# Loading layer 2's first two tiles ahead of time, into buffers that layer 1 has finished with

## The chip, the cores and the metric

The kernel runs on one core of a Trainium2 chip. The metric is the device time of one execution in microseconds (us), lower is better. Five engines work side by side and signal each other through semaphores: TensorE (PE, matrix products, with its weight loads shown as PEld), VectorE (DVE), ScalarE (ACT), GpSimd (POOL), and SyncE (SP), which here issues nearly all DMA transfers between HBM and the on-chip buffers.

## The reference

Two graph layers over 2048 nodes with 512 features and a dense 2048 x 2048 adjacency matrix, cut to what matters:

```python
h = relu(layernorm(x))
q = quantise(relu(quantise(h) @ quantise(weight)))        # small whole numbers
x = x + scale * (adj @ q)                                 # "layer 1" of the kernel
h = relu(layernorm(x))
S = (adj + adj.T) * 0.5 + eye                             # symmetrised
dinv = sum(S, axis=1) ** -0.5
x = x + adj @ (dinv[:, None] * S * dinv[None, :] @ h)     # "layer 2": S product, "layer 3": adj product
```

## The kernel before

There are three products with a 2048 x 2048 matrix, called layers 1, 2 and 3. Each is cut into chunks of output tiles of 128 rows: `CHUNKS` lists chunks 0 to 2 (6, 5 and 5 tiles, layer 1), 3 and 4 (8 tiles each, layer 2), 5 and 6 (layer 3). A chunk runs over 16 steps k = 0 to 15, one for each tile of 128 source rows. A step goes through four engines:

- SP (`load_step`) loads a tile of the transposed adjacency into slot k % 4 of the ring `stage_t` and, in layers 1 and 2, a tile of the adjacency itself into the same slot of `stage_a`. Before it writes a slot it waits until `split_lo` four steps earlier has read it, and for `stage_a` in layer 1 also until ScalarE has summed its rows (`rows_summed`).
- ACT (`split_hi`) writes the upper part of the tile as fp32r into `w_hi[k % 2]`, once TensorE is done with the step two before; in layer 1 it also sums the `stage_a` tile (`sum_rows`), for the degrees.
- DVE (`split_lo`) writes what is left over into `w_lo[k % 2]`.
- PE (`step`) multiplies: two products for each output tile in layer 1, three in layer 2.

In layer 2 the tile has first to be symmetrised: `symmetrise` (DVE) adds `stage_a` onto `stage_t` and then twice the identity onto one 128 x 128 block. For k = 1 of chunk 3 GpSimd does this (`symmetrise_early`), and DVE passes its signal on (`pass_symmetrised`).

Every engine runs its instructions strictly in the order in which the program lists them, and a wait holds up all that stands behind it on that engine. Around the border of chunk 2 and chunk 3 the order on DVE is written out by hand: `split_lo` of step 13 of chunk 2; `inverse_roots(2)`, `scale_z` and `split_z(0, 2)`, which prepare layer 2's moving operand; `split_lo` of step 14; `symmetrise(3, 0, 0)`; `split_lo` of step 15; then chunk 3. GpSimd runs `root_degrees(2)`, which needs degrees that DVE makes ahead of step 13, and right behind it `symmetrise_early`. SP has one list of loads, chunk after chunk, step after step.

The buffers `wgt`, `wgt_q` and `sup` are used while chunk 0 runs, for the quantised weights and the small product, and by nothing after it.

Of the kernel before, what the change touches and what calls it, by code (L numbers as in the profile page):

```python
# [45 lines left out]
def quantised_gnn_block(nc, x, adj, adj_t, weight, scalars, out):  # L46
# [3 lines left out]
    QT = T // 4  # L50
    HALF = KC // 2
    WIDE = max(n for _, n in CHUNKS) * P
    EDGE = WIDE // 2
# [4 lines left out]
    adj_rows = adj.rearrange("(t p) i -> t p i", p=P)  # L58
    adj_t_rows = adj_t.rearrange("(t p) i -> t p i", p=P)

    with ExitStack() as ctx:
# [3 lines left out]
        def sem(name):  # L65
            return ctx.enter_context(nc.semaphore(name))
# [5 lines left out]
        stage_t = sb("stage_t", [P, RING, WIDE])  # L72
        stage_a = sb("stage_a", [P, RING, WIDE])
        w_hi = sb("w_hi", [P, 2, WIDE], F32R)
        w_lo = sb("w_lo", [P, 2, WIDE], F32R)
        wgt = sb("wgt", [P, KC, D])
# [67 lines left out]

        hi_ready, lo_ready, weights_used = sem("hi_ready"), sem("lo_ready"), sem("weights_used")
        hi_first, lo_first = sem("hi_first"), sem("lo_first")
        lo_early = sem("lo_early")
        rows_summed = sem("rows_summed")
        sym_added, sym_ready = sem("sym_added"), sem("sym_ready")
# [16 lines left out]

        def u_pair(k):
            return k

        def z_pair(k):  # L170
            return T // 2 + k
# [8 lines left out]
        @block.sync  # L180
        def _(sp):
            def load_x(n, j):

                if not isinstance(n, int) or n > 0:
                    sp.wait_ge(x_loaded[j], 16 * n)
                sp.dma_start(x_sb[:, 4 * n + j, :], x_rows[4 * n + j]).then_inc(x_loaded[j], 16)

            def load_step(c, n, j):

                first, tiles = CHUNKS[c]  # L190
                cols = slice(first * P, (first + tiles) * P)
                g = T * c + 4 * n + j
                a_cols = cols
                if LAYER[c] == 1:
                    a_first, a_tiles = SUMMED[c]
                    a_cols = slice(a_first * P, (a_first + a_tiles) * P)
                reused = c > 0 or not isinstance(n, int) or n > 0
                after_sums = LAYER[c] == 1 or (c == 3 and isinstance(n, int))

                def load_t():  # L200
                    if reused:

                        sp.wait_ge(lo_ready, g - RING + 1)
# [24 lines left out]
            for j in range(4):  # L228
                load_x(2, j)
            load_x(3, 0)  # L230
            load_x(3, 1)
            load_step(0, 1, 0)
            load_x(3, 2)
            load_step(0, 1, 1)
            load_x(3, 3)
            load_step(0, 1, 2)
            load_step(0, 1, 3)
            with sp.Fori(2, QT) as n:
                for j in range(4):
                    load_step(0, n, j)  # L240
            for c in range(1, len(CHUNKS)):
                for j in range(4 if c == 3 else 0):
                    load_step(c, 0, j)
                with sp.Fori(1 if c == 3 else 0, QT) as n:
                    for j in range(4):
                        load_step(c, n, j)
            with sp.Fori(0, T // 2) as t:
                store(sp, t, stored)
            for t in range(T // 2, T, 2):
                store(sp, t, stored)  # L250
            sp.wait_ge(stored, 16 * (T // 2 + T // 4))
# [3 lines left out]
        def _(pool):  # L255
# [61 lines left out]

            def symmetrise_early():

                pool.wait_ge(t_loaded[1], 16 * (QT * 3 + 1))  # L320
                pool.wait_ge(a_loaded[1], 16 * (QT * 3 + 1))
                nc.gpsimd.tensor_tensor(stage_t[:, 1, :], stage_t[:, 1, :], stage_a[:, 1, :],
                                        ALU.add).then_inc(sym_early, 1)
                pool.wait_ge(sym_early, 1)
                nc.gpsimd.tensor_tensor(stage_t[:, 1, P:2 * P], stage_t[:, 1, P:2 * P], two_i[:, 0, :],  # L325
                                        ALU.add).then_inc(sym_early, 1)


# [14 lines left out]
        def _(act):  # L343
# [24 lines left out]
            def split_hi(c, n, j):  # L368

                tiles = CHUNKS[c][1]  # L370
                g = T * c + 4 * n + j
                if LAYER[c] == 2:
                    act.wait_ge(sym_ready, g - 3 * T + 1)
                else:
                    act.wait_ge(t_loaded[j], 16 * (QT * c + n + 1))

                if not isinstance(n, int) or n > 0 or j >= 2:
                    act.wait_ge(weights_used, (T - 1) * c + 4 * n + j - 1)
                elif c > 0 and j == 0:
                    act.wait_ge(weights_used, (T - 1) * c)  # L380
                elif c > 0:
                    act.wait_ge(tile_done, tiles_before[c])
                if c == 3 and isinstance(n, int) and 4 * n + j == 0:

                    nc.scalar.activation(w_hi[:, j, :EDGE], stage_t[:, j, :EDGE], ACT.Copy).then_inc(hi_first, 1)
                    nc.scalar.activation(w_hi[:, j, EDGE:], stage_t[:, j, EDGE:], ACT.Copy).then_inc(hi_ready, 1)
                    return
                sums = {"accum_out": parts[:, c, bass.ds(4 * n + j, 1)]} if LAYER[c] == 1 else {}
                nc.scalar.activation(w_hi[:, j % 2, :tiles * P], stage_t[:, j, :tiles * P], ACT.Copy,  # L389
                                     **sums).then_inc(hi_ready, 1)  # L390

            def sum_rows(c, n, j):
# [116 lines left out]
        def _(dve):  # L509
# [59 lines left out]
            def split_lo(c, n, j):  # L569

                first, cols = 0, CHUNKS[c][1] * P
                if c == 3 and isinstance(n, int) and 4 * n + j == 0:
                    dve.wait_ge(hi_first, 1)
                    nc.vector.tensor_tensor(w_lo[:, j, :EDGE], stage_t[:, j, :EDGE], w_hi[:, j, :EDGE].bitcast(F32),
                                            ALU.subtract).then_inc(lo_first, 1)
                    first = EDGE
                dve.wait_ge(hi_ready, T * c + 4 * n + j + 1)
                nc.vector.tensor_tensor(w_lo[:, j % 2, first:cols], stage_t[:, j, first:cols],  # L578
                                        w_hi[:, j % 2, first:cols].bitcast(F32), ALU.subtract).then_inc(lo_ready, 1)

            def pass_lo(k):
# [10 lines left out]
            def symmetrise(c, n, j):  # L592


                k = 4 * n + j
                done = T * (c - 3) + k + 1
                dve.wait_ge(t_loaded[j], 16 * (QT * c + n + 1))
                dve.wait_ge(a_loaded[j], 16 * (QT * c + n + 1))
                nc.vector.tensor_tensor(stage_t[:, j, :], stage_t[:, j, :], stage_a[:, j, :],  # L599
                                        ALU.add).then_inc(sym_added, 1)  # L600
                dve.wait_ge(sym_added, done)
                block_at = bass.ds((4 * (n % 2) + j) * P, P)
                which = n // 2 if c == 3 else 1 - n // 2
                nc.vector.tensor_tensor(stage_t[:, j, block_at], stage_t[:, j, block_at], two_i[:, which, :],  # L604
                                        ALU.add).then_inc(sym_ready, 1)

            def add_x(t):
# [439 lines left out]
```

## Time and profile before

| what | us |
|---|---|
| median of 3 timed runs | 514.64 (513.79 to 515.78) |
| profiled execution, its own time | 512.54 |
| its span on the core | 510.8 |
| PE busy in the span | 498.0 |
| DVE busy | 272.1 |
| ACT busy | 202.7 |
| POOL busy | 62.0 |

Times in the rows count from the start of the span. A timeline row gives an instruction's start, its duration, its engine and line, what it writes and reads, and in square brackets how long the engine was idle before it and who ended that. A matrix product's row overlaps the next one: 0.39 us each, but one every 0.227 us. The granted clock of TensorE is 1.00 of the higher of its two levels in every stretch that is used here.

### The profile page before, as it was taken

What the parts mean: (1) busy time and instruction counts of PE and PEld (TensorE: products, weight loads), DVE (VectorE), ACT (ScalarE), POOL (GpSimd) and SP (SyncE); (2) the same over time, 40 slices, a digit from 0 to 9 for tenths busy, and PEclk for the clock granted to TensorE, in tenths of its full rate; (3) what the DMA queues carried; (4) which work ended last, traced back from release to release, by engine and by line L of the source; (5) the groups of instructions that cost most, each with busy time, mean ns of one, the idle gap of its engine ahead of it and who ended that gap; (6) DMA issues with size and microseconds to landing.
All of it is one profiled execution on the core that took longest, in us unless ns stands there. A gap on an engine that the chain in (4) does not pass through costs nothing.

```text
span 510.8 us, 6996 instructions
## 1 busy us (share of the span) xinstructions
PE 498.0 (98%) x2215; PEld 396.3 (78%) x2215; DVE 272.1 (53%) x432; ACT 202.7 (40%) x344; POOL 62.0 (12%) x133
## 2 busy tenths in 40 slices
PE   6899999999998999999999999999999999999997
PEld 2467777888886888888888888888888888888885
DVE  6888886457758975655854544342112153112125
ACT  3677776776684534412512112332121121121120
POOL 4654520122402410000000000000000000000000
PEclk8999999999999999999999999999999999999999
DMA  8967569999998756456566463232332332322604
GB/s 255 358 217 278 193 207 255 320 335 248 236 233 335 236 193 214 168 200 209 168 208 202 169 210 114 88 119 82 96 110 82 101 106 82 105 100 82 218 30 164
DMA packets 32994, 93.55 MB, mean 183 GB/s; under 512 B 3792, under 2 KB 5840, under 8 KB 32976
## 3 DMA queue, kind: packets, MB, share of 16 engines
q1 hardware_dynamic: 32400, 92.29, 55.6%
q10 hardware_dynamic: 576, 1.05, 0.6%
q8 instruction: 8, 0.13, 0.1%
q14 instruction: 10, 0.08, 0.0%
HBM read 89.13 MB, written 4.19 MB: 183 GB/s over the span
## 4 chain that ended last, share of the span: by engine, by line
PE 90%; DVE 2%; DMA 1%; ACT 0%; issue 0%; POOL 0%; SPq 0%; POOLq 0%; DVEq 0%; ACTq 0%
PE bank L961 88%; PE bank L930 2%; DMA stage_t<-in_adj_t 1%; DVE x_sb L649 1%; PE bank L919 1%; DVE stage_t L599 0%; ACT w_hi L389 0%; ACT y L350 0%; POOL rstd L275 0%; DVE w_lo L578 0%; ACT stage_a L396 0%; DVE y L531 0%; DVE xq L539 0%; POOL eps L273 0%; SPq L209 0%
## 5 line engine op out<-in xcount | busy, mean ns | idle before, releaser
L961 PE MATMUL bank<-moving,w_hi 128*128 (+1 forms) x1280 | 417.2, 391 | 3.4 <-DVE w_lo L578 2.3
L961 PE MATMUL bank<-moving,w_lo 128*128 (+1 forms) x768 | 299.4, 390 | 0.0
L961 PEld LDWEIGHTS bank<-moving,w_hi 128*128 128x128 f32 x1280 | 240.3, 188 | 56.5 <-DVE w_lo L578 2.7
L578 DVE TENSOR_TENSOR w_lo<-stage_t,w_hi 128x1024 fp32r<-128x1024 f32 (+3 forms) x110 | 117.7, 1070 | 212.1 <-ACT w_hi L389 211.7
L389 ACT ACTIVATE w_hi<-stage_t 128x1024 fp32r<-128x1024 f32 (+2 forms) x111 | 103.8, 935 | 269.3 <-PE bank L961 262.1
L961 PEld LDWEIGHTS bank<-moving,w_lo 128*128 128x128 f32 x768 | 144.2, 188 | 28.7
L599 DVE TENSOR_TENSOR stage_t<-stage_t,stage_a 128x1024 f32<-128x1024 f32 x31 | 37.8, 1218 | 2.7 <-DMA stage_t<-in_adj_t 2.7
L396 ACT ACTIVATE stage_a<-stage_a 128x768 f32<-128x768 f32 (+2 forms) x48 | 36.4, 759 | 0.0
L350 ACT ACTIVATE y<-x_sb,bias,rstd 128x512 f32<-128x512 f32 (+1 forms) x16 | 13.0, 813 | 14.3 <-POOL bias L281 14.2
L930 PE MATMUL bank<-wgt_q,xq_t 128*128 128x512 bf16 x64 | 16.8, 382 | 0.6 <-DVE wgt_q L702 0.4
L972 PE MATMUL bank<-two_i,ident 128*128 128x512 bf16 x35 | 11.7, 499 | 2.4 <-POOL two_i L264 2.4
L404 ACT ACTIVATE y<-x_sb,z_bias,z_scale 128x512 f32<-128x512 f32 x16 | 12.8, 800 | 0.0
L649 DVE TENSOR_TENSOR x_sb<-bank,x_sb 128x512 f32<-128x512 f32 x16 | 10.3, 687 | 3.8 <-PE bank L961 3.8
L287 POOL COPY mean<-mv 128x1 f32<-128x1 f32 x16 | 4.7, 296 | 61.4 <-DVE mv L621 61.4
L275 POOL TENSOR_TENSOR rstd<-eps,minus_half 128x1 f32<-128x1 f32 x16 | 12.0, 751 | 1.3
L930 PEld LDWEIGHTS bank<-wgt_q,xq_t 128*128 128x128 bf16 x64 | 5.0, 98 | 9.2 <-issue 3.1
L610 DVE SCALAR_TENSOR_TENSOR x_sb<-bank,cst,x_sb 128x512 f32<-128x512 f32 x16 | 11.2, 743 | 1.1 <-POOL stage_t L325 1.1
L366 ACT ACTIVATE sup<-bank,cst 128x512 f32<-128x512 f32 x16 | 10.7, 670 | 1.0 <-PE bank L930 1.0
L636 DVE TENSOR_TENSOR moving<-y,moving 128x512 fp32r<-128x512 f32 x16 | 11.0, 684 | 0.2 <-ACT moving L410 0.2
L616 DVE BATCH_NORM_STATS2 bn<-x_sb 128x6 f32<-128x512 f32 (+1 forms) x16 | 11.0, 685 | 0.0
L604 DVE TENSOR_TENSOR stage_t<-stage_t,two_i 128x128 f32<-128x128 f32 (+2 forms) x31 | 9.1, 292 | 3.5 <-DVE stage_t L599 2.7
L512 DVE BATCH_NORM_STATS2 bn<-x_sb 128x6 f32<-128x512 f32 (+1 forms) x16 | 10.9, 682 | 0.0
(73 smaller groups left out, 177.2 us busy)
## 6 DMA issues: line engine op xcount, KB each, us to landing
stage_t<-in_adj_t SPq DMA_DIRECT2D x64, 512.0 KB, 3.7
stage_a<-in_adj SPq DMA_DIRECT2D x32, 512.0 KB, 4.9
stage_t<-in_adj_t SPq DMA_DIRECT2D x32, 320.0 KB, 4.4
stage_a<-in_adj SPq DMA_DIRECT2D x16, 448.0 KB, 5.6
stage_t<-in_adj_t SPq DMA_DIRECT2D x16, 384.0 KB, 4.8
stage_a<-in_adj SPq DMA_DIRECT2D x16, 384.0 KB, 4.7
x_sb<-in_x SPq DMA_DIRECT2D x16, 256.0 KB, 4.6
stage_a<-in_adj SPq DMA_DIRECT2D x16, 192.0 KB, 4.5
```

The costliest lines, as they stand in the source:

```text
L275: nc.gpsimd.tensor_tensor(rstd0[:, j:j + 1], eps0[:, j:j + 1], minus_half[:, 0:1], ALU.pow).then_inc(rstd0_done, 1)
L350: nc.scalar.activation(y0[:, j % 2, :], x_sb[:, t, :], ACT.Relu, scale=rstd0[:, j:j + 1], bias=bias0[:, j:j + 1]).then_inc(y_ready, 1)
L389: nc.scalar.activation(w_hi[:, j % 2, :tiles * P], stage_t[:, j, :tiles * P], ACT.Copy, **sums).then_inc(hi_ready, 1)
L396: nc.scalar.activation(stage_a[:, j, :tiles * P], stage_a[:, j, :tiles * P], ACT.Copy, accum_out=parts[:, 3 + c, bass.ds(4 * n + j, 1)]).t ...
L404: nc.scalar.activation(z_full[:, j % 2, :], x_sb[:, t, :], ACT.Relu, scale=z_scale[:, bass.ds(t, 1)], bias=z_bias[:, bass.ds(t, 1)]).then_ ...
L578: nc.vector.tensor_tensor(w_lo[:, j % 2, first:cols], stage_t[:, j, first:cols], w_hi[:, j % 2, first:cols].bitcast(F32), ALU.subtract).th ...
L599: nc.vector.tensor_tensor(stage_t[:, j, :], stage_t[:, j, :], stage_a[:, j, :], ALU.add).then_inc(sym_added, 1)
L610: nc.vector.scalar_tensor_tensor(out=x_sb[:, t, :], in0=bank[:, t % BANKS, :], scalar=cst[:, 3:4], in1=x_sb[:, t, :], op0=ALU.mult, op1=AL ...
L649: nc.vector.tensor_tensor(x_sb[:, t, :], bank[:, t % BANKS, :], x_sb[:, t, :], ALU.add).then_inc(tile_read, 1)
L930: last = nc.tensor.matmul(support, xq_t[:, j % 2, i, :], wgt_q[:, i, :], start=(i == 0), stop=(i == KC - 1))
L961: mm = nc.tensor.matmul(bank[:, t % BANKS, :], w[:, i * P:(i + 1) * P], mov, start=(first and m == 0), stop=(last and m == len(passes) - 1))
L972: nc.tensor.matmul(bank[:, 5, :], ident[:], filler, start=True, stop=True)
```

## The change

The first two tiles of layer 2 (chunk 3, k = 0 and 1) no longer go through the ring. `load_early(0)` puts k = 0 into the two halves of `wgt`; SP issues its two transfers of 512 KB in chunk 2 behind the loads of step 7. `load_early(1)` puts k = 1 into `sup` and `wgt_q`, behind the loads of step 11. They wait for nothing, and they have semaphores of their own (`early_loaded`). The two ring slots that they leave free take k = 4 and k = 5, which SP now asks for ahead of k = 2 and 3, and for these the slots are free as soon as steps 12 and 13 of chunk 2 are done with them. Readers of k = 0 and 1 (`symmetrise`, `symmetrise_early`, `split_hi`, `split_lo`) read the new places, and the counts for slots 0 and 1 are one load lower from chunk 3 on (`loads_of`). The order of instructions on ACT, DVE, POOL and PE is as before. The loop of SP over chunks 1 to 6 is written out around this place.

```diff
+        early_t = [wgt[:, 0:2, :].rearrange("p h d -> p (h d)"), sup[:, :, :].rearrange("p h d -> p (h d)")]
+        early_a = [wgt[:, 2:4, :].rearrange("p h d -> p (h d)"),
+                   wgt_q[:, :, :].rearrange("p h d -> p (h d)").bitcast(F32)]
...
+        def loads_of(c, n, j):
+            return QT * c + n + (0 if c >= 3 and j < 2 else 1)
...
-                after_sums = LAYER[c] == 1 or (c == 3 and isinstance(n, int))
+                after_sums = LAYER[c] == 1 or (c == 3 and isinstance(n, int) and 4 * n + j < 6)
+                if c == 3 and isinstance(n, int) and n == 1 and j < 2:
+                    g -= RING
...
-            for c in range(1, len(CHUNKS)):
-                for j in range(4 if c == 3 else 0):
-                    load_step(c, 0, j)
-                with sp.Fori(1 if c == 3 else 0, QT) as n:
+            def load_early(i):
+                cols = slice(0, WIDE)
+                sp.dma_start(early_t[i], adj_t_rows[i][:, cols]).then_inc(early_loaded[i], 16)
+                sp.dma_start(early_a[i], adj_rows[i][:, cols]).then_inc(early_loaded[i], 16)
...
+            with sp.Fori(0, 2) as n:
+                for j in range(4):
+                    load_step(2, n, j)
+            load_early(0)
+            for j in range(4):
+                load_step(2, 2, j)
+            load_early(1)
+            for j in range(4):
+                load_step(2, 3, j)
+            for k in (4, 5, 2, 3):
+                load_step(3, k // 4, k % 4)
...
             def symmetrise_early():
 
-                pool.wait_ge(t_loaded[1], 16 * (QT * 3 + 1))
-                pool.wait_ge(a_loaded[1], 16 * (QT * 3 + 1))
-                nc.gpsimd.tensor_tensor(stage_t[:, 1, :], stage_t[:, 1, :], stage_a[:, 1, :],
-                                        ALU.add).then_inc(sym_early, 1)
+                pool.wait_ge(early_loaded[1], 16 * 2)
+                nc.gpsimd.tensor_tensor(early_t[1], early_t[1], early_a[1], ALU.add).then_inc(sym_early, 1)
...
+                if c == 3 and isinstance(n, int) and k == 0:
+                    dve.wait_ge(early_loaded[0], 16 * 2)
+                    nc.vector.tensor_tensor(both, both, early_a[0], ALU.add).then_inc(sym_added, 1)
```

On SP, at the end of chunk 2 in the program, the loop over its steps ran into the loads of chunk 3 (1024 columns), which stand here for k = 0 to 2:

```order
L204 DMA stage_t<-in_adj_t 128x640
L209 ISA
L209 DMA stage_a<-in_adj 128x384
L244 REGISTER_ALU
L244 COMPARE_AND_BRANCH
L209 DMA stage_a<-in_adj 128x1024
L204 DMA stage_t<-in_adj_t 128x1024
```

Now the loop covers steps 0 to 7 alone, and the transfers of k = 0 and k = 1 stand among the written-out loads of steps 8 to 15 of chunk 2 (640 and 384 columns); the first of them:

```order
L265 REGISTER_ALU
L265 COMPARE_AND_BRANCH
L259 DMA wgt<-in_adj_t 128x1024
L260 DMA wgt<-in_adj 128x1024
L220 DMA stage_t<-in_adj_t 128x640
L225 DMA stage_a<-in_adj 128x384
```

So two transfers of 1024 columns moved past eight steps' loads, and two more past four.

On POOL, the same place ahead of chunk 3, before (the sum over two tiles is `symmetrise_early`, with what each instruction waits for):

```order
L290 TENSOR_TENSOR rstd1<-eps1,minus_half 128x1 [waits eps1_done]
L315 TENSOR_TENSOR root<-deg_safe,minus_half 128x4 [waits deg_ready] x2
L322 TENSOR_TENSOR stage_t<-stage_t,stage_a 128x1024 [waits a_loaded1,t_loaded1]
L325 TENSOR_TENSOR stage_t<-stage_t,two_i 128x128 [waits sym_early]
L315 TENSOR_TENSOR root<-deg_safe,minus_half 128x4 [waits deg_ready]
```

and now:

```order
L328 TENSOR_TENSOR rstd1<-eps1,minus_half 128x1 [waits eps1_done]
L353 TENSOR_TENSOR root<-deg_safe,minus_half 128x4 [waits deg_ready] x2
L359 TENSOR_TENSOR sup<-sup,wgt_q 128x1024 [waits early_loaded1]
L361 TENSOR_TENSOR sup<-sup,two_i 128x128 [waits sym_early]
L353 TENSOR_TENSOR root<-deg_safe,minus_half 128x4 [waits deg_ready]
```

The order is the same; what moved is the load that the sum waits for.

## Rows read from the trace of the kernel before

**Rows 1.** The chain that ended last: start, us, what.

```profile
147.18 7.14 DMA stage_t<-in_adj_t
...
154.35 1.24 DVE stage_t L599
...
156.69 346.02 PE bank L961 x1525
```

**Rows 2.** Timeline of PE, steps 14 and 15 of chunk 2.

```profile
151.99 0.39 PE L961 MATMUL bank<-moving,w_hi 128*128 128x512 f32 x1
...
154.03 0.39 PE L961 MATMUL bank<-moving,w_lo 128*128 128x512 f32 x1
156.69 0.50 PE L961 MATMUL bank<-moving,w_hi 128*128 128x512 f32 x1 [2.28 <-DVE w_lo L578]
```

**Rows 3.** Timeline of DVE, steps 13 to 15 of chunk 2.

```profile
148.56 0.83 DVE L578 TENSOR_TENSOR w_lo<-stage_t,w_hi 128x640 fp32r<-128x640 f32 x1 [0.86 <-ACT w_hi L389]
149.31 0.15 DVE L793 TENSOR_TENSOR dinv<-root,mask 128x4 f32<-128x4 f32 x1
...
149.84 0.69 DVE L636 TENSOR_TENSOR moving<-y,moving 128x512 fp32r<-128x512 f32 x1
150.84 0.82 DVE L578 TENSOR_TENSOR w_lo<-stage_t,w_hi 128x640 fp32r<-128x640 f32 x1 [0.31 <-ACT w_hi L389]
...
155.82 0.82 DVE L578 TENSOR_TENSOR w_lo<-stage_t,w_hi 128x640 fp32r<-128x640 f32 x1
```

**Rows 4.** Timeline of ACT, steps 8 and 15 of chunk 2.

```profile
136.27 0.74 ACT L389 ACTIVATE w_hi<-stage_t 128x640 fp32r<-128x640 f32 x1 [0.94 <-PE bank L961]
...
152.25 0.74 ACT L389 ACTIVATE w_hi<-stage_t 128x640 fp32r<-128x640 f32 x1 [0.23 <-PE bank L961]
```

**Rows 5.** Timeline of POOL around the border.

```profile
147.78 1.01 POOL L315 TENSOR_TENSOR root<-deg_safe,minus_half 128x4 f32<-128x4 f32 x1 [8.14 <-DVE deg_safe L787]
158.25 2.46 POOL L322 TENSOR_TENSOR stage_t<-stage_t,stage_a 128x1024 f32<-128x1024 f32 x1 [9.46 <-DMA stage_t<-in_adj_t]
160.79 0.46 POOL L325 TENSOR_TENSOR stage_t<-stage_t,two_i 128x128 f32<-128x128 f32 x1
```

**Rows 6.** Timeline of DVE early in chunk 0.

```profile
18.85 0.43 DVE L551 TENSOR_SCALAR moving<-sup 128x512 fp32r<-128x512 f32 x1
...
22.05 0.48 DVE L545 TENSOR_SCALAR sup<-sup,cst 128x512 f32<-128x512 f32 x1
22.56 1.94 DVE L551 TENSOR_SCALAR moving<-sup 128x512 fp32r<-128x512 f32 x1
...
35.99 0.96 DVE L578 TENSOR_TENSOR w_lo<-stage_t,w_hi 128x768 fp32r<-128x768 f32 x1 [0.30 <-ACT w_hi L389]
```

**Rows 7.** Timeline of POOL early in chunk 0.

```profile
22.13 2.08 POOL L301 TENSOR_TENSOR w_lo<-stage_t,w_hi 128x768 fp32r<-128x768 f32 x1
...
36.07 0.92 POOL L281 TENSOR_TENSOR bias<-zero_col,mean_rstd 128x1 f32<-128x1 f32 x1
```

**Rows 8.** Timeline of SP in chunk 2, steps 7 and 8.

```profile
127.22 0.33 SPq L209 DMA_DIRECT2D stage_a<-in_adj  x1
129.01 0.33 SPq L204 DMA_DIRECT2D stage_t<-in_adj_t  x1
```

**Rows 9.** Stretches: us, busy time by engine, TensorE clock, DMA share, GB/s.

```profile
100.00:104.00 4.00, 4.00 (x19) 3.19 (x18) 2.08 (x4) 3.28 (x8) 0.88 (x3) 1.00 1.00 342
...
136.00:140.00 4.00, 4.00 (x19) 3.29 (x19) 2.40 (x8) 3.49 (x10) 1.89 (x4) 1.00 0.97 234
140.00:144.00 4.00, 4.00 (x19) 3.29 (x18) 2.14 (x7) 3.30 (x9) 0.00 (x0) 1.00 0.87 222
...
152.00:154.00 2.00, 2.00 (x10) 1.68 (x9) 0.00 (x0) 1.77 (x6) 0.00 (x0) 1.00 1.09 248
...
158.00:160.00 2.00, 2.00 (x10) 1.66 (x9) 2.00 (x4) 0.46 (x1) 1.75 (x1) 1.00 1.03 422
```

**Rows 10.** DMA issues: how many, size, median us from issue to landing.

```profile
stage_t<-in_adj_t SPq DMA_DIRECT2D x32, 320.0 KB, 4.4
```

More of the change, by code:

```diff
@@ L146, in quantised_gnn_block @@
         hi_first, lo_first = sem("hi_first"), sem("lo_first")
+        early_loaded = [sem(f"early_loaded{i}") for i in range(2)]
         lo_early = sem("lo_early")
@@ L168, in u_pair, with from_transpose @@
             return k
+        early_t = [wgt[:, 0:2, :].rearrange("p h d -> p (h d)"), sup[:, :, :].rearrange("p h d -> p (h d)")]
+        early_a = [wgt[:, 2:4, :].rearrange("p h d -> p (h d)"),
+                   wgt_q[:, :, :].rearrange("p h d -> p (h d)").bitcast(F32)]
+        def from_transpose(c, n, j):
+            if c == 3 and isinstance(n, int) and n == 0 and j < 2:
+                return early_t[j]
+            return stage_t[:, j, :]
+        def loads_of(c, n, j):
+            return QT * c + n + (0 if c >= 3 and j < 2 else 1)
         def z_pair(k):
@@ L240, in _ @@
                     load_step(0, n, j)
-            for c in range(1, len(CHUNKS)):
-                for j in range(4 if c == 3 else 0):
-                    load_step(c, 0, j)
-                with sp.Fori(1 if c == 3 else 0, QT) as n:
+            def load_early(i):
+                cols = slice(0, WIDE)
+                sp.dma_start(early_t[i], adj_t_rows[i][:, cols]).then_inc(early_loaded[i], 16)
+                sp.dma_start(early_a[i], adj_rows[i][:, cols]).then_inc(early_loaded[i], 16)
+            with sp.Fori(0, QT) as n:
+                for j in range(4):
+                    load_step(1, n, j)
+            with sp.Fori(0, 2) as n:
[5 more added lines that the diff above has]
+            load_early(1)
+            for j in range(4):
+                load_step(2, 3, j)
+            for k in (4, 5, 2, 3):
+                load_step(3, k // 4, k % 4)
+            for k in range(6, 8):
+                load_step(3, 1, k % 4)
+            with sp.Fori(2, QT) as n:
+                for j in range(4):
+                    load_step(3, n, j)
+            for c in range(4, len(CHUNKS)):
+                with sp.Fori(0, QT) as n:
                     for j in range(4):
@@ L318, in symmetrise_early @@
             def symmetrise_early():
-                pool.wait_ge(t_loaded[1], 16 * (QT * 3 + 1))
-                pool.wait_ge(a_loaded[1], 16 * (QT * 3 + 1))
-                nc.gpsimd.tensor_tensor(stage_t[:, 1, :], stage_t[:, 1, :], stage_a[:, 1, :],
-                                        ALU.add).then_inc(sym_early, 1)
+                pool.wait_ge(early_loaded[1], 16 * 2)
+                nc.gpsimd.tensor_tensor(early_t[1], early_t[1], early_a[1], ALU.add).then_inc(sym_early, 1)
                 pool.wait_ge(sym_early, 1)
-                nc.gpsimd.tensor_tensor(stage_t[:, 1, P:2 * P], stage_t[:, 1, P:2 * P], two_i[:, 0, :],
+                nc.gpsimd.tensor_tensor(early_t[1][:, P:2 * P], early_t[1][:, P:2 * P], two_i[:, 0, :],
                                         ALU.add).then_inc(sym_early, 1)
@@ L374, in split_hi @@
                 else:
-                    act.wait_ge(t_loaded[j], 16 * (QT * c + n + 1))
+                    act.wait_ge(t_loaded[j], 16 * loads_of(c, n, j))
                 if not isinstance(n, int) or n > 0 or j >= 2:
@@ L383, in split_hi @@
                 if c == 3 and isinstance(n, int) and 4 * n + j == 0:
-                    nc.scalar.activation(w_hi[:, j, :EDGE], stage_t[:, j, :EDGE], ACT.Copy).then_inc(hi_first, 1)
-                    nc.scalar.activation(w_hi[:, j, EDGE:], stage_t[:, j, EDGE:], ACT.Copy).then_inc(hi_ready, 1)
+                    nc.scalar.activation(w_hi[:, j, :EDGE], early_t[0][:, :EDGE], ACT.Copy).then_inc(hi_first, 1)
+                    nc.scalar.activation(w_hi[:, j, EDGE:], early_t[0][:, EDGE:], ACT.Copy).then_inc(hi_ready, 1)
                     return
                 sums = {"accum_out": parts[:, c, bass.ds(4 * n + j, 1)]} if LAYER[c] == 1 else {}
-                nc.scalar.activation(w_hi[:, j % 2, :tiles * P], stage_t[:, j, :tiles * P], ACT.Copy,
+                nc.scalar.activation(w_hi[:, j % 2, :tiles * P], from_transpose(c, n, j)[:, :tiles * P], ACT.Copy,
                                      **sums).then_inc(hi_ready, 1)
@@ L573, in split_lo @@
                     dve.wait_ge(hi_first, 1)
-                    nc.vector.tensor_tensor(w_lo[:, j, :EDGE], stage_t[:, j, :EDGE], w_hi[:, j, :EDGE].bitcast(F32),
+                    nc.vector.tensor_tensor(w_lo[:, j, :EDGE], early_t[0][:, :EDGE], w_hi[:, j, :EDGE].bitcast(F32),
                                             ALU.subtract).then_inc(lo_first, 1)
@@ L577, in split_lo @@
                 dve.wait_ge(hi_ready, T * c + 4 * n + j + 1)
-                nc.vector.tensor_tensor(w_lo[:, j % 2, first:cols], stage_t[:, j, first:cols],
+                nc.vector.tensor_tensor(w_lo[:, j % 2, first:cols], from_transpose(c, n, j)[:, first:cols],
                                         w_hi[:, j % 2, first:cols].bitcast(F32), ALU.subtract).then_inc(lo_ready, 1)
@@ L596, in symmetrise @@
                 done = T * (c - 3) + k + 1
[L597 to L600, printed above, removed]
+                both = from_transpose(c, n, j)
+                if c == 3 and isinstance(n, int) and k == 0:
+                    dve.wait_ge(early_loaded[0], 16 * 2)
+                    nc.vector.tensor_tensor(both, both, early_a[0], ALU.add).then_inc(sym_added, 1)
+                else:
+                    dve.wait_ge(t_loaded[j], 16 * loads_of(c, n, j))
+                    dve.wait_ge(a_loaded[j], 16 * loads_of(c, n, j))
+                    nc.vector.tensor_tensor(both, both, stage_a[:, j, :], ALU.add).then_inc(sym_added, 1)
                 dve.wait_ge(sym_added, done)
@@ L603, in symmetrise @@
                 which = n // 2 if c == 3 else 1 - n // 2
-                nc.vector.tensor_tensor(stage_t[:, j, block_at], stage_t[:, j, block_at], two_i[:, which, :],
+                nc.vector.tensor_tensor(both[:, block_at], both[:, block_at], two_i[:, which, :],
                                         ALU.add).then_inc(sym_ready, 1)
```

## The prediction

> **What bounds the kernel now.** I read the chain that ended last first, since the share of busy time (PE 98%) says little about where the other 2% lie. From chunk 1 on the chain is TensorE, with one break: a load issued at 147.18 lands 7.14 us later, DVE symmetrises it at 154.35, and from 156.69 TensorE runs 346.02 us without another pause [rows 1]. So the only TensorE time to be had behind the start is in that break. The timeline of PE gives its size [rows 2]: nine products lie between 151.99 and 154.03, so one starts every 0.227 us; the next was due at 154.26 and came at 156.69, **2.43 us late**. The product after a pause also runs a little long (0.50 instead of 0.39), a tenth of a us that would go with the break.
>
> What waited there is step 15 of chunk 2, still layer 1, and not chunk 3: the releaser is `split_lo` of 640 columns at 155.82 [rows 3]. Its own input was ready long before: `split_hi` of step 15 ran from 152.25 to 152.99 [rows 4]. It stood on DVE behind `symmetrise(3, 0, 0)`, which waited for the load of tile 0. It is a wait at the head of a queue: a tile that TensorE needs only in the next chunk held up one that it needed at once.
>
> **The change part by part.** *The load of tile 0.* It is now issued behind the loads of step 7, the last of which went out at 127.22 [rows 8], some 20 us ahead of where it was. DVE gets to `symmetrise(3, 0, 0)` when `split_lo` of step 14 (150.84, 0.82 long) is through [rows 3], so its load is there, and its wait is gone for certain. What is late next, if nothing else moved: from the start of the sum to the start of `split_lo` of step 15 took 155.82 - 154.35 = 1.47 us [rows 1, 3]. From 151.66 that gives 153.13, the end of `split_lo` at 153.95, and TensorE needs it at 154.26. The whole 2.43 us would go, with 0.3 us to spare.
>
> *The load of tile 1, and who waits for that.* GpSimd's sum for k = 1 is next in its queue behind `root_degrees(2)`, which ended at 147.78 + 1.01 = 148.79. In the kernel before it then sat idle for 9.46 us until its load had come, and ran at 158.25 [rows 5], when DVE was adding up results from PSUM. With tile 1 asked for behind step 11, the load comes before 148.79, and the sum starts there: beside DVE's tightest stretch, steps 13 to 15.
>
> What two such instructions do to each other is to be seen early in chunk 0. A GpSimd subtraction of 768 columns stood from 22.13 to 24.21; DVE's `sup` instruction was running until 22.53, and DVE's next, which takes 0.43 us elsewhere, was on its engine for 1.94 us and ended at 24.50, just behind GpSimd's [rows 6, 7]. The other way round, a GpSimd instruction of one column issued at 36.07 lasted 0.92 us and ended at 36.99, as DVE's `split_lo` did at 36.95 [rows 6, 7]. So one holds the other up for the whole of its instruction, and the one that waited goes next. What the rows do not show is a DVE `tensor_tensor` held by GpSimd: the one at 22.56 is a `tensor_scalar`. I take the hold to be mutual, since `split_lo`, a `tensor_tensor`, held GpSimd.
>
> The Trainium skill has a rule for it (SBUF — State Buffer, section "Who interferes with whom"): a VectorE instruction with two inputs in SBUF contends with a GpSimd instruction that reads SBUF, and the second one blocks fully until the first is done. It speaks against this change: by it the hold is full, which is the sum below, and with no hold at all the break would close. The trace agrees for the two pairs above; for a `tensor_tensor` held by GpSimd it has no row.
>
> The price of the hold: 768 columns took from 22.53 to 24.21, 1.68 us, so 1024 take 2.24; the sum itself shows 2.46 at 158.25 [rows 5]. I take 2.3. The second GpSimd instruction, on the 128 columns of the diagonal (0.46), may also come in between: 0 to 0.46, and I take 0.35, as it follows 0.08 us behind the first [rows 5] and DVE is then among very short instructions.
>
> The sum. DVE's `split_lo` of step 13 starts at 148.56, ahead of GpSimd, and ends at 149.39. Then GpSimd holds until 149.39 + 2.3 = 151.69. DVE's instructions from 149.31 to the end of `split_z` at 149.84 + 0.69 = 150.53 [rows 3] cost 1.22 us: 152.91. With 0.35 for the diagonal, 153.26. `split_lo` of step 14, 0.82: 154.08. TensorE follows 0.05 us later (155.82 + 0.82 = 156.64, then 156.69): **154.13, where step 14 was due at 151.99**. So the break is not gone, it has moved one step forward, at 2.1 us. Step 14 is ten products, 2.27 us: step 15 could begin at 156.40. DVE's part for step 15 is done at 154.08 + 1.47 + 0.82 + 0.05 = 156.42, so that it is no later. Against 156.69 that leaves a gain of about **0.3 us**. With the ends of the two prices (2.24 and 0; 2.46 and 0.46) step 15 begins at 156.0 to 156.7, a gain of 0.7 to 0.0 us. ACT does not come in: it reads through no instruction that waits for GpSimd here.
>
> *DMA traffic in chunk 2.* Four transfers of 512 KB, 2.1 MB, now lie between the loads of steps 8 to 15. Chunk 2 leaves the DMA engines little spare: they are busy 0.87 to 0.97 of the time at 222 to 234 GB/s [rows 9]. From 127.6 to 152, some 24 us, 0.7 to 3.2 us are free; take 2. The ring gives more cover: the load of step 8 is issued at 129.01 and needed at 136.27 [rows 4, 8], 7.3 us, and such a load lands after 4.4 [rows 10], so 2.9 us are over. The price of 2.1 MB: 5.0 us at 422 GB/s (158 to 160), 8.5 at 248 (152 to 154), 6.1 at 342, the rate of chunk 1 with its queue full [rows 9]. Less 2, 2.9 and 0.3 that PE itself is ahead, the stall is 0 at the first, 3.3 at the second and 0.9 at the third. I take 0 for the forecast, as a full queue and rows of 4 KB are nearest to the first, and keep the others for a rival and the range.
>
> *The ring for k = 2 to 5.* Tiles 4 and 5 are asked for where tiles 0 and 1 were, tiles 2 and 3 in the same places as before. Tile 2 is needed two steps of chunk 3 later than tile 0 (24 products, 5.4 us each), which covers 0.3 or even 2.4 us by which TensorE may be earlier; without it, a late tile 2 would cost its lateness. DVE's wait for GpSimd in the results of chunk 2 goes too, but TensorE did not stall there, so it is worth nothing. SP issues no more transfers than before, each 0.33 us [rows 8], while it would wait anyway.
>
> Sum: 2.43 us gained, 2.1 lost: 0.3 us, from 512.54 (span 510.8 and 1.7 around it) to 512.2 in the profiled run. That run is 2.1 us under the median of the timed ones; nothing in it tells where the others lose that, so I carry the difference over: 514.64 - 0.3 = **514.3 us**.
>
> **The rivals.** *Full gain.* GpSimd does not hold DVE's `tensor_tensor`, or gives way to it: the break closes, 2.4 us and the tenth, 512.1. For it: no row shows such a hold. Against it: `split_lo` held GpSimd to the end, and a lock that works one way only would be odd.
>
> *Starved ring (slower).* The early transfers go ahead of the loads of steps 8 to 15, and the DMA engines don't catch up: ACT waits for tile 12 or one behind it, and TensorE with it. It decides from a price of about 2.6 us for a pair of transfers; at 342 GB/s (3.1 us for a pair) it costs 0.9 us, and with the 0.3 won the time is 515.2; at 248 GB/s 3.3 us, 517.6. For it: the DMA share of 0.97. Against: with the queue full chunk 1 moved 342 GB/s, so the 0.97 of chunk 2 is partly waiting.
>
> *The change does not do what it says:* tile 1 lands after 148.79, so GpSimd starts later. Then it holds DVE ahead of step 15's `split_lo` instead of step 14's, for the same 2.3 us and more; the break keeps its place, and the time is 514.0 to 515.
>
> **How the numbers follow.** Forecast (moved break, no starving): 0.56, time 513.9 to 514.7. Starved ring: 0.20, 515.0 to 517.6. Full gain: 0.15, about 512.1. Late tile 1: 0.09. The range of 8 in 10 takes in the full gain and the starved ring up to a price between its two ends: 511.9 to 516.2. A measurement of this kernel tells 0.5%, 2.6 us, from no change. The full gain lies just at that bound, so about half of it counts as faster, and a little more as the break may be longer in the timed runs: 0.11. Slower by that much needs the upper end of the starved ring: 0.07. Same: 0.82.
>
> **What would show it.** Right: PE has no pause at step 15 but one of about 2 us ahead of step 14; GpSimd's sum starts near 148.9; DVE's `dinv` instruction, 0.15 us before, lasts over 2 us; DVE waits for no load at the sum of tile 0. Full gain: no pause in PE at the border, and `split_lo` of step 14 near 150.8. Starved ring: ACT's `split_hi` of some step from 8 to 15 released by a DMA, and landing times of 320 KB loads well over 4.4 us. The prediction is wrong altogether if TensorE pauses in chunk 3, where it did not before.

## The result and the profile after

| what | before | changed |
|---|---|---|
| median of 5 timed runs each, us | 514.5 (512.98 to 515.78) | 511.93 (510.94 to 512.27) |
| profiled execution, its own time | 512.54 | 512.13 |
| its span | 510.8 | 510.3 |

The ratio is 0.995, with a 95% interval of 0.9927 to 0.9974: the changed kernel is faster by 2.6 us, just at the bound of 0.5% that the prediction named. That lies just inside the lower end of the stated range (511.9 to 516.2), and 2 us below the forecast's own band (513.9 to 514.7). The two profiled executions differ by only 0.4 us. So there are two questions: whether the break went where the prediction sent it, and where the other 2 us come from.

The chain that ended last of the changed kernel (start, us, what), where [rows 1] had a DMA and one DVE sum:

```profile
78.14 69.66 PE bank L1001 x304
...
147.88 0.84 ACT w_hi L425 x2
...
148.74 0.83 DVE w_lo L614
149.57 2.30 DVE dinv L833
...
152.06 0.35 DVE z_scale L666
...
153.99 348.30 PE bank L1001 x1535
```

No DMA stands at the break any more. TensorE runs 1535 products after the break instead of 1525, so the break lies ten products earlier, one step of chunk 2. The largest piece is a new one: `dinv`, an instruction on 128 x 4 elements, holds the chain for 2.30 us. The timeline of PE at that place (start, duration; [rows 2] before):

```profile
152.00 0.39 PE L1001 MATMUL bank<-moving,w_lo 128*128 x1
153.99 0.50 PE L1001 MATMUL bank<-moving,w_hi 128*128 128x512 f32 x1 [1.60 <-DVE w_lo L614]
```

Step 14 was due at 152.00 + 0.23 = 152.23 and came at 153.99, 1.76 us late. This is the only wait of PE from there up to 172. DVE beside it ([rows 3] before; the sum of tile 0 now writes `wgt`):

```profile
148.74 0.83 DVE L614 TENSOR_TENSOR w_lo<-stage_t,w_hi 128x640 fp32r<-128x640 f32 x1 [0.81 <-ACT w_hi L425]
149.48 2.37 DVE L833 TENSOR_TENSOR dinv<-root,mask 128x4 f32<-128x4 f32 x1
151.89 0.17 DVE L835 TENSOR_SCALAR half_dinv<-dinv 128x4 f32<-128x4 f32 x1
151.97 0.43 DVE L666 TENSOR_TENSOR z_scale<-rstd,dinv 128x3 f32<-128x3 f32 x1
...
153.12 0.82 DVE L614 TENSOR_TENSOR w_lo<-stage_t,w_hi 128x640 fp32r<-128x640 f32 x1
153.85 1.22 DVE L636 TENSOR_TENSOR wgt<-wgt 128x1024 f32<-128x1024 f32 x1
...
155.31 0.82 DVE L614 TENSOR_TENSOR w_lo<-stage_t,w_hi 128x640 fp32r<-128x640 f32 x1
```

and GpSimd ([rows 5] before):

```profile
148.01 1.01 POOL L353 TENSOR_TENSOR root<-deg_safe,minus_half 128x4 f32<-128x4 f32 x1 [8.27 <-DVE deg_safe L827]
148.99 2.84 POOL L359 TENSOR_TENSOR sup<-sup,wgt_q 128x1024 f32<-128x1024 f32 x1
151.91 0.47 POOL L361 TENSOR_TENSOR sup<-sup,two_i 128x128 f32<-128x128 f32 x1
```

The sum follows `root` without a wait, so tile 1 was there. It is listed for 2.84 us, as it had to let `split_lo` of step 13 finish (148.74 + 0.83 = 149.57); from there to its end at 151.83 are 2.26 us. `dinv` ends at 151.85, 0.02 us behind it. The second instruction of GpSimd does the same on a small scale: `z_scale` takes 0.43 instead of 0.15.

Last, the DMA traffic in chunk 2, in the windows view (the stretch, then busy time of PE, PEld, DVE, ACT and POOL, PE's granted clock, DMA share, GB/s; [rows 9] before):

```profile
136.00:140.00 4.00, 4.00 (x19) 3.31 (x18) 2.40 (x8) 3.39 (x10) 1.89 (x4) 1.00 1.06 361
140.00:144.00 4.00, 4.00 (x19) 3.25 (x18) 2.23 (x7) 3.29 (x8) 0.00 (x0) 1.00 1.01 330
144.00:148.00 4.00, 4.00 (x19) 3.22 (x18) 2.85 (x7) 3.29 (x11) 0.00 (x0) 1.00 1.09 367
```

The engines moved 361 and 330 GB/s where they had moved 234 and 222 at a share of 0.97 and 0.87. A load of the ring took 4.9 us from issue to landing in the median, where it had taken 4.4 [rows 10]; the other profiles of the kernel before have 4.4 to 4.8, those of the changed one 5.0, so a few tenths go with the early loads:

```profile
stage_t<-in_adj_t SPq DMA_DIRECT2D x32, 320.0 KB, 4.9
```

Of steps 8 to 14 one, step 12, had its `split_hi` released by its load, 0.54 us after the instruction ahead of it on ACT:

```profile
145.66 0.74 ACT L425 ACTIVATE w_hi<-stage_t 128x640 fp32r<-128x640 f32 x1 [0.54 <-DMA stage_t<-in_adj_t]
```

TensorE did not stall for it. `split_lo` of step 12 was through at 146.53 + 0.82 = 147.35, and its products began in their turn:

```profile
147.62 0.39 PE L1001 MATMUL bank<-moving,w_hi 128*128 x1
```

That step 14 was due at 152.23 and not at 151.99 has grown product by product: between 140 and 146 us one started every 0.231 us, where it had been 0.228. In the second profile of the kernel before, described below, it is 0.231 there too, with no early load, so no run ties these 0.24 us to the DMA traffic.

### The profile page after: what moved, and what is told of

It is laid out like the page before. It is cut to its first block, busy times and chain, and to the rows that moved or that the text cites. A ratio compares the mean times of both kernels' runs of the same rounds, so it can differ in the third digit from the quotient of the medians.

```text
span 510.3 us, 6936 instructions
## 1 busy us (share of the span) xinstructions
PE 498.0 (98%) x2215; PEld 396.2 (78%) x2215; DVE 274.4 (54%) x432; ACT 202.7 (40%) x344; POOL 60.8 (12%) x133
## 4 chain that ended last, share of the span: by engine, by line
PE 91%; DVE 2%; issue 0%; ACT 0%; POOL 0%; POOLq 0%; DVEq 0%; ACTq 0%
PE bank L1001 89%; PE bank L970 2%; DVE x_sb L689 1%; PE bank L959 1%; DVE dinv L833 0%; DVE w_lo L614 0%; ACT w_hi L425 0%; POOL rstd L313 0%; ACT y L386 0%; DVE moving L676 0%; DVE y L567 0%; DVE xq L575 0%; DVE z_scale L666 0%; POOL eps L311 0%; POOL bias L319 0%
## 5 line engine op out<-in xcount | busy, mean ns | idle before, releaser
L614 DVE TENSOR_TENSOR w_lo<-stage_t,w_hi 128x1024 fp32r<-128x1024 f32 (+2 forms) x108 | 115.8, 1072 | 213.2 <-ACT w_hi L425 212.8
L425 ACT ACTIVATE w_hi<-stage_t 128x1024 fp32r<-128x1024 f32 (+2 forms) x110 | 102.7, 934 | 268.9 <-PE bank L1001 264.4
L640 DVE TENSOR_TENSOR stage_t<-stage_t,stage_a 128x1024 f32<-128x1024 f32 x30 | 36.5, 1218 | 0.0
L682 DVE SCALAR_TENSOR_TENSOR moving<-bank,half_dinv,moving 128x512 fp32r<-128x512 f32 x16 | 10.7, 741 | 0.0
```

The lines of the kernel that those rows point to most:

```text
L425: nc.scalar.activation(w_hi[:, j % 2, :tiles * P], from_transpose(c, n, j)[:, :tiles * P], ACT.Copy, **sums).then_inc(hi_ready, 1)
L614: nc.vector.tensor_tensor(w_lo[:, j % 2, first:cols], from_transpose(c, n, j)[:, first:cols], w_hi[:, j % 2, first:cols].bitcast(F32), ALU ...
L640: nc.vector.tensor_tensor(both, both, stage_a[:, j, :], ALU.add).then_inc(sym_added, 1)
```

## The experiments

The theories: (A) the break moved, since GpSimd's sum holds DVE; (B) the early loads starve the ring; and, for the 2 us that the profiled pair doesn't show, (C) most executions of the kernel before lose more at the border than its profiled one does. Ratios are to executions of the kernel before that ran beside the experiment: 24 shared ones, 514.89 in the median, for the pair again, the late sum and the changed order on DVE, and 19 others, also 514.89, for the two kernels with other early loads.

**Both kernels again.** No edit; the pair was timed and profiled anew.

> The kernel before, unchanged, profiled a second time. Question: the profiled runs of before and after differ by 0.4 us (512.54 and 512.13), the timed medians by 2.6 (514.5 and 511.93). Theory A (the break varies): TensorE's pause ahead of step 15 hangs on when tile 0 lands, so it differs from execution to execution and was short in the profiled one; here the pause is between 2.4 and 5 us and the span is 508.3 plus the pause. Theory B (it lies elsewhere): the pause is again 2.4 us, and if the span is above 510.8, the rest is in another place.

> The changed kernel, profiled a second time. Theory A: its pause ahead of step 14 is set by GpSimd's sum and not by a landing, so it is again 1.7 to 1.9 us and the span 510.0 to 510.5. Theory B: pause and span vary by 1 us or more.

The kernel before: 514.62 (511.51 to 517.14, 12 runs), ratio to the shared runs 0.9986 (0.9959 to 1.0013). The changed one: 512.01 (510.99 to 512.46, 7 runs), ratio 0.9938 (0.9915 to 0.9962). The gain is there again, and so is the difference in spread: 5.6 us against 1.5. The new profile of the kernel before has two breaks. PE's timeline:

```profile
153.00 0.39 PE L961 MATMUL bank<-moving,w_lo 128*128 128x512 f32 x1
155.85 0.50 PE L961 MATMUL bank<-moving,w_hi 128*128 128x512 f32 x1 [2.47 <-DVE w_lo L578]
...
158.03 0.39 PE L961 MATMUL bank<-moving,w_lo 128*128 128x512 f32 x1
159.26 0.50 PE L961 MATMUL bank<-moving,w_hi 128*128 128x512 f32 x1 [0.84 <-DVE w_lo L574]
```

The first is that of [rows 2], now 155.85 - 153.23 = 2.62 us. The second is new, 159.26 - 158.26 = 1.00 us, at the first product of chunk 3. DVE and GpSimd there:

```profile
156.32 2.88 DVE L574 TENSOR_TENSOR w_lo<-stage_t,w_hi 128x512 fp32r<-128x512 f32 x1
```

```profile
156.09 2.57 POOL L322 TENSOR_TENSOR stage_t<-stage_t,stage_a 128x1024 f32<-128x1024 f32 x1 [8.37 <-DMA stage_t<-in_adj_t]
```

The `split_lo` of tile 0, 0.68 us elsewhere, took 2.88: it ended at 159.20, 0.54 us after GpSimd's sum (158.66), about what its own work needs. In the first profile GpSimd's sum began at 158.25 [rows 5], behind this split; here its tile came earlier against DVE, and the sum fell upon it. So the hold occurs in the kernel before too, and landing times decide whether it hurts.

**GpSimd's sum beside DVE, with no load moved.** The kernel before, with a sum of 1024 columns on dead data behind `root_degrees(2)`, which is where the changed kernel's sum runs:

```diff
+            dead = wgt[:, 0:2, :].rearrange("p h d -> p (h d)")
+            nc.gpsimd.tensor_tensor(dead, dead, wgt[:, 2:4, :].rearrange("p h d -> p (h d)"), ALU.add)
```

> The kernel before with one more instruction on GpSimd right behind root_degrees(2): a sum of 1024 columns over buffers that nothing uses any more; its result is not used, and no load is moved. Theory 1 (GpSimd's sum holds DVE's instructions with two inputs): DVE's dinv instruction, 0.15 us before, lasts 2.2 to 2.4 us, and TensorE pauses about 1.6 us ahead of step 14 (1.76 less what the diagonal's instruction adds); the break ahead of step 15 shrinks by as much, as it ends with tile 0's landing. Rival (the loads cause the pause at step 14): dinv stays at 0.15 us, no pause at step 14.

There is one execution, of 514.39, so its time tells little; the profile decides. `dinv` on DVE, the sum on GpSimd, and PE:

```profile
149.69 2.37 DVE L795 TENSOR_TENSOR dinv<-root,mask 128x4 f32<-128x4 f32 x1
```

```profile
149.14 2.90 POOL L337 TENSOR_TENSOR wgt<-wgt 128x1024 f32<-128x1024 f32 x1
```

```profile
153.92 0.50 PE L963 MATMUL bank<-moving,w_hi 128*128 128x512 f32 x1 [1.32 <-DVE w_lo L580]
...
157.85 0.50 PE L963 MATMUL bank<-moving,w_hi 128*128 128x512 f32 x1 [1.33 <-DVE w_lo L580]
```

`dinv` takes the same 2.37 us as in the changed kernel, without any early load. A pause ahead of step 14 appears, and the one ahead of step 15 is still there, 1.5 us each. Theory A holds: the pause of the changed kernel is the hold, and not the traffic.

**The sum put where DVE can bear it.** The changed kernel, with GpSimd waiting until DVE has split tile 0 of chunk 3:

```diff
             def symmetrise_early():
+                pool.wait_ge(lo_ready, 3 * T + 1)
                 pool.wait_ge(early_loaded[1], 16 * 2)
```

> The changed kernel with one more wait: GpSimd's sum for tile 1 starts only when DVE has split tile 0 of chunk 3. Theory 1 (GpSimd's sum holds DVE): the pause ahead of step 14 (1.76 us) is gone, no new pause at the border, span 508.4 to 508.7 against 510.3, time 1.8 us less than the changed kernel. Rival (the early transfers make chunk 2's loads late, and that is the pause): the pause stays within 0.3 us, span 510.3. Second rival (the late sum delays step 1 of chunk 3): a pause of up to 1 us there.

The time was 510.73 (510.43 to 511.61, 6 runs), ratio 0.9921 (0.9897 to 0.9945): the best of all, 1.3 us under the changed kernel beside it, less than the 1.8 of its pause. DVE, GpSimd and the window in which PE had stood still:

```profile
149.41 0.16 DVE L834 TENSOR_TENSOR dinv<-root,mask 128x4 f32<-128x4 f32 x1
```

```profile
156.73 2.40 POOL L360 TENSOR_TENSOR sup<-sup,wgt_q 128x1024 f32<-128x1024 f32 x1 [7.71 <-DVE w_lo L615]
```

```profile
152.00:154.00 2.00, 2.00 (x11) 1.65 (x10) 1.97 (x3) 1.78 (x6) 0.00 (x0) 1.00 1.12 289
```

`dinv` is back at 0.16, and PE is busy for all of the 2 us. What is late next stands in the chain of waits:

```profile
159.21 0.47 POOL sup L362
...
159.93 1.07 DVE x_sb L651 x2
...
161.25 1.23 DVE w_lo L615
...
162.52 338.28 PE bank L1002 x1491
```

DVE now waits for GpSimd's sum in the results of chunk 2, and `split_lo` of step 1 behind it is 0.3 us late for PE. With pauses of 0.11 and 0.07 us at 138.68 and 161.30 this is what was not won.

**The order on DVE alone.** The kernel before, with `symmetrise(3, 0, 0)` behind `split_lo` of step 15 and its `split_z`:

```diff
             split_lo(2, 3, 2)
-            symmetrise(3, 0, 0)
             split_lo(2, 3, 3)
             split_z(0, 3)
+            symmetrise(3, 0, 0)
```

> The kernel before with one line moved on DVE: symmetrise(3, 0, 0) stands behind split_lo of step 15 and split_z(0, 3); all loads as before. If the queue order was all of the break: step 15 starts on time, no pause anywhere, span 508.3. If the load is what is late and the queue order only decides who waits: step 15 starts on time, but chunk 3 starts about 0.8 us late (sum at 154.35, upper part at 155.9, remainder at 156.6 to 157.3, due at 156.5), and step 1 of chunk 3 about 1.3 us late, as GpSimd still gets tile 1 at 158.2; span about 510.4.

513.43 (511.92 to 514.95, 12 runs), ratio 0.9973 (0.9956 to 0.9991): under half of the gain. PE:

```profile
156.25 0.39 PE L961 MATMUL bank<-moving,w_lo 128*128 128x512 f32 x1
158.29 0.73 PE L961 MATMUL bank<-moving,w_hi 128*128 128x512 f32 x2 [1.65 <-DVE w_lo L574]
...
160.25 0.40 PE L961 MATMUL bank<-moving,w_lo 128*128 128x512 f32 x1
161.77 0.50 PE L961 MATMUL bank<-moving,w_hi 128*128 128x512 f32 x1 [1.12 <-DVE x_sb L610]
```

Step 15 comes on time. The pause goes to the next place that needs tile 0, the first product of chunk 3, at 158.29 - 156.48 = 1.81 us, and one of 1.3 us follows inside that step, where DVE's `split_lo` of tile 0 was held by GpSimd for 2.89 us. Tile 0 lands too late even for its own step in this execution, so the order alone does not do; the full gain needs the earlier load.

**The starved ring.** The changed kernel with both tiles asked for behind step 7:

```diff
             load_early(0)
+            load_early(1)
             for j in range(4):
                 load_step(2, 2, j)
-            load_early(1)
```

> The changed kernel with the two transfers of tile 1 moved up: all four transfers (2.1 MB) go out behind the loads of step 7. In the changed kernel the load of step 8 landed at 136.06, 0.2 us ahead of its use, and that of step 12 at 145.64, 0.2 us late for ACT. If the ring starves by what is queued ahead: two more transfers of 1.3 us make the load of step 8 about 2.4 us late, TensorE pauses 2 us ahead of step 8 or 9, and the time is 1.7 to 2.3 us above the changed kernel. If the ring's cover is wider than that: no pause there, the time within 0.3 us of the changed kernel's.

515.29 (513.36 to 516.7, 10 runs), ratio 1.0014 (0.9989 to 1.004): the whole gain is lost, 3.3 us above the changed kernel's 512.01. ACT and PE:

```profile
137.75 0.74 ACT L425 ACTIVATE w_hi<-stage_t 128x640 fp32r<-128x640 f32 x1 [3.47 <-DMA stage_t<-in_adj_t]
```

```profile
137.00 0.39 PE L1001 MATMUL bank<-moving,w_lo 128*128 x1
139.59 0.49 PE L1001 MATMUL bank<-moving,w_hi 128*128 x1 [2.19 <-DVE w_lo L614]
```

ACT stood 3.47 us ahead of `split_hi` of step 8, against 0.94 in [rows 4], until its load was there, and PE came 139.59 - 137.23 = 2.36 us late. The profiled execution is the fastest of the ten, 513.36; what the others lose beyond these 2.36 us no trace shows. Theory B names a real danger; spreading the four transfers over two places keeps clear of it.

**Tile 0 early, tile 1 not.** Tile 1 comes through the ring again, second behind tile 4, and GpSimd sums it there (cut to its core):

```diff
-            load_early(1)
...
-            for k in (4, 5, 2, 3):
+            for k in (4, 1, 2, 3):
...
-                pool.wait_ge(early_loaded[1], 16 * 2)
-                nc.gpsimd.tensor_tensor(early_t[1], early_t[1], early_a[1], ALU.add).then_inc(sym_early, 1)
+                pool.wait_ge(t_loaded[1], 16 * (QT * 3 + 1))
+                pool.wait_ge(a_loaded[1], 16 * (QT * 3 + 1))
+                nc.gpsimd.tensor_tensor(stage_t[:, 1, :], stage_t[:, 1, :], stage_a[:, 1, :],
+                                        ALU.add).then_inc(sym_early, 1)
```

> The changed kernel with only tile 0 early; tile 1 comes through the ring, second in the order behind tile 4. Theory 1: no GpSimd sum beside steps 13 to 15, so no pause ahead of step 14 or 15; but GpSimd gets tile 1 at about 158 and is done at 161.2, so step 1 of chunk 3, due at 162.0, starts at about 163.7: one pause of 1.7 us, span about 510.1. Rival (tile 1 early is needed for nothing): no pause at all, span 508.4.

512.42 (511.33 to 514.45, 10 runs), ratio 0.9966 (0.9939 to 0.9993). No pause at step 14 or 15. DVE and PE:

```profile
161.84 1.41 DVE L651 SCALAR_TENSOR_TENSOR x_sb<-bank,cst,x_sb 128x512 f32<-128x512 f32 x2 [1.95 <-POOL stage_t L362]
```

```profile
162.64 0.73 PE L1002 MATMUL bank<-moving,w_hi 128*128 128x512 f32 x2 [0.45 <-DVE x_sb L651]
```

DVE waits 1.95 us for GpSimd's tile 1, and PE for a bank that DVE has still to empty, 0.6 us, then 0.3 at 164.43: less than expected, and inside step 0 instead of behind it. The early load of tile 0 alone takes the break of [rows 1] away, and in this execution costs less than the changed kernel's 1.8 us.

**More profiles of the same kernels**, for theory C. No edit.

> The kernel before, unchanged, profiled a third time. So far its executions span 509.7 to 515.6 us, at a mean granted clock of 1.000 down to 0.989; the changed kernel's 509.1 to 510.7 at 0.997 or more. Theory A (the clock falls behind the break): where the mean clock is 0.993 or less, the profile shows a stretch at the lower level right behind the pause at the border, and products there start every 0.45 us instead of 0.227. Theory B (the pauses alone are longer): TensorE keeps its rate behind the pause, and the pauses at the border add up to 3 us and more; any stretch at the lower level lies at the start or the end.

> The kernel before, profiled a fourth time; the same two theories: A, a stretch of lower clock behind the border's pause where the mean clock is 0.993 or less; B, pauses alone, and their sum explains the span: 508 us plus the pauses.

> The kernel before, a fifth profile. The third one, at a mean granted clock of 0.993, had 3.4 us at the lower level right behind the border's pause; early_tile0, also at 0.993, had its second low stretch at the start instead. Theory A (the border's pause lowers the clock in most executions of the kernel before): at a mean of 0.993 or less there is a low stretch between 154 and 165 us. Theory C (the low stretches lie at the start in most of them): none there.

> The kernel before, a sixth profile, for the same question: A, a low stretch between 154 and 165 us where the mean clock is 0.993 or less, two such stretches in a row at 0.990; C, none there.

> The changed kernel, a third profile: a pause of 1.7 to 1.9 us ahead of step 14, no other, no low stretch of the clock between 150 and 165 us, span 510.0 to 510.6.

All profiled executions of the two kernels, from PE's timeline and windows:

| execution | own time | pause at step 15 (changed: 14) | first product of chunk 3 | granted clock 0.50 behind it |
|---|---|---|---|---|
| before, the one of the prediction | 512.54 | 2.43 | none | none |
| before, again | 512.83 | 2.62 | 1.00 | none |
| before, third | 513.53 | 1.98 | none | 157.0 to 160.4 |
| before, fourth | 512.83 | 2.57 | 1.00 | none |
| before, fifth | 515.61 | 3.30 | none | 156.2 to 163.0 |
| before, sixth | 514.88 | 2.66 | none | 157.7 to 161.1 |
| changed | 512.13 | 1.76 | none | none |
| changed, again | 512.01 | 1.80 | none | none |
| changed, third | 512.25 | 1.60 | none | none |

The last pause, 1.60, is a tenth below what was expected of it. Two of the rows need a word: the second and fourth lose some 1.2 us more in pauses than the first and are only 0.3 us longer, since TensorE was 1.1 to 1.2 us earlier at the end of chunk 0 (its last small product starts at 76.06 and 76.22, against 77.27); these two have no low stretch of the clock at the start. In the fifth GpSimd's sum fell on the split of tile 0 too, which took 2.86 us; no pause follows there, since the products of step 15 ran at the lower clock until 161.4.

The windows of the kernel before, third profile (columns as above):

```profile
153.90:156.10 2.20, 0.39 (x2) 0.00 (x0) 2.17 (x4) 0.82 (x3) 0.00 (x0) 1.00 0.91 320
...
157.00:160.40 3.40, 3.40 (x10) 2.63 (x9) 2.85 (x5) 0.85 (x2) 3.11 (x2) 0.50 1.02 419
160.40:164.00 3.60, 3.60 (x18) 2.96 (x17) 3.09 (x5) 2.40 (x3) 0.24 (x1) 1.00 0.87 345
```

and its products in the third window:

```profile
157.25 0.63 PE L961 MATMUL bank<-moving,w_hi 128*128 128x512 f32 x1
157.68 0.63 PE L961 MATMUL bank<-moving,w_lo 128*128 128x512 f32 x1
```

PE is busy throughout, but at a granted clock of 0.50, the lower level (1.2 GHz): one product every 0.43 us instead of 0.227. The eight of that window at 0.20 us extra make 1.6 us, which no pause shows. In the fifth the clock is low for twice as long, from the last part of the break on:

```profile
156.20:157.40 1.20, 0.41 (x1) 0.41 (x2) 1.20 (x3) 1.16 (x3) 0.16 (x1) 0.50 1.02 416
157.40:160.80 3.40, 3.40 (x9) 2.62 (x9) 3.40 (x3) 1.32 (x2) 3.16 (x2) 0.50 0.95 390
```

Pauses and slow products together come to some 3.6 us in the second to fourth profile, 6 in the fifth and 4.3 in the sixth, an estimate from their timelines. All five lose more at the border than the first, with its 2.4, as theory C has it. The mean of the six is 3.9, against 1.7 in the changed kernel: 2.2 us of the 2.6 to 2.9 that were measured. The rest no trace shows.

The timed runs list a mean clock for each execution. Of the 61 executions of the kernel before beside these experiments 37 have 0.993 or less, with a median span of 513.5; the other 24 have 511.7; all together 513.0. The 13 of the changed kernel have 0.997 or more, and 510.2 (509.1 to 510.7). A mean doesn't say where the clock was low. In the three profiles of the kernel before at 0.993 or less it was low at the border, besides a short stretch ahead of 30 us that the changed kernel has too; in the profile with tile 0 alone early, also 0.993, it was the start alone. Nor does the mean tell how much of the 2.8 us between the medians goes with the lower clock and how much with the pauses: of those 24, the eight at 0.999 or more have 510.5 and the thirteen at 0.997 have 513.0, and the one low stretch that 0.997 stands for in the profiles can lie at the start or, it may be, at the border.

## Why the prediction was right, and where it was wrong

- **The break ahead of step 15 goes:** right, in all three profiles of the changed kernel. DVE waits for no load at the sum of tile 0.
- **GpSimd's sum holds DVE, and the break moves to step 14:** right. `dinv` 2.37 us instead of 0.15, step 14 at 153.99 against 154.13 forecast. The hold measured 2.26 us (2.3 taken), the diagonal 0.28 (0.35). `dinv` itself ended with the hold, so its 0.15 was counted twice. That a `tensor_tensor` of DVE is held, for which the prediction had no row, is shown by `dinv` and by the dead sum. Of the two pairs that the prediction took for the hold only the one at 36.07 has a DVE instruction with two inputs from SBUF; the `tensor_scalar` at 22.56 reads one. The rule of the Trainium skill (SBUF — State Buffer, "Who interferes with whom"), that the later of two such instructions blocks fully, agrees with these rows: 2.37 us with the early load and 2.37 without it.
- **Net gain 0.3 us in the profiled pair:** 0.41 measured. 2.43 - 1.76 = 0.67, less the 0.24 by which step 14 was due later, for which the forecast had no term.
- **No starving:** right. TensorE had no pause at steps 8 to 13, but for 0.07 us at step 12 in the third profile. The shares of 0.87 to 0.97 in [rows 9] overstated the load: the same engines moved 330 to 367 GB/s as soon as more was queued. With the two tiles put together the ring does starve, 2.36 us.
- **The step that failed** is the last one of the sum: "nothing in it tells where the others lose that, so I carry the difference over: 514.64 - 0.3". The difference of 2.1 us between the profiled run and the median was taken for something that both kernels share. It was part of what the change removes. The break hangs on when tiles 0 and 1 land: it measured 1.98 to 3.30 us in six profiles, with 1.00 more in two where GpSimd's sum fell on the split of tile 0, and in three of six TensorE ran behind it at the lower clock. The changed kernel's pause hangs on the order of instructions, 1.60 to 1.80; none of its three profiles has a low clock behind it, and the mean clock of all 13 executions is 0.997 or more. The term "2.43 us gained" was right for one execution and too small for the five others that were profiled; the measured gain, 2.6 to 2.9 us, is near what the full gain would have given, by another way. That 511.93 lies inside the range, by 0.03 us, is luck: that end was set for the full gain, which did not come about.

What stays open is why the clock fell behind some breaks and not others: it fell behind one of 1.98, and not behind those of 2.57 and 2.62, nor behind the 2.36 of the kernel with both tiles behind step 7, nor behind the 1.60 to 1.80 of the changed kernel. That a break causes it is argued from where it stands, and not shown. Also not tried: GpSimd's sum at a place between its early and its late one, which might save the last 0.3 us.

## What to carry to other kernels

When a stall hangs on the landing of a load, profile several executions before pricing it: one profile gives one landing time, and a wide spread of the timed runs, as here 5.6 us against 1.5, can mean that there is more to win than the profiled break. A load that is moved earlier also releases its consumer earlier, so look up what that consumer will then run beside; here a wait of one line for GpSimd was worth another 1.3 us. The busy share of the DMA engines did not tell what they had to spare: 0.97 went with 234 GB/s, and 1.06 with 361.

## What the runs showed of the hardware

- A GpSimd sum of two 1024-column operands made a DVE instruction of 4 columns last 2.37 us instead of 0.15, and one of 512 columns 2.88 instead of 0.68. In the changed kernel GpSimd's sum got its turn between two DVE instructions that stood directly behind each other (`split_lo` and `dinv`).
- A break of 1.98 us was followed by TensorE at half its clock from 157.0 to 160.4, 1.6 us lost while PE counts as busy; in another profile one of 2.62 us was not.
- SP's issue of step 8's load took 1.26 us behind the early transfers, and 0.33 in the kernel before [rows 8]:

```profile
128.93 1.26 SPq L220 DMA_DIRECT2D stage_t<-in_adj_t  x1
```
